# One half of a far maximum moved ahead of the guard in VectorE's order

## What was changed

In each slot VectorE takes columns 0 to 511 of the front unit's first tile before the guard of the mid unit; the other half of that tile's maximum stays behind the guard. Before, both halves stood behind it. No instruction is added or removed.

```diff
@@ -744,8 +744,10 @@
                 dve_row_low(dve, before[0])
             if mid:
                 dve_far_top(dve, *mid)
+            top(0, 0)
+            if mid:
                 dve_guard(dve, mid[0])
-            top(0)
+            top(0, 1)
             top(1)
             low(0)
             if mid:
```

## The program it belongs to

```python
def _cope(q, sim, pos_emb):
    G = sigmoid(sim)
    P = flip(cumsum(flip(G, -1), -1), -1)      # how far a key lies, in gates
    P = minimum(P, 63)
    E = einsum('bnc,ct->bnt', q, pos_emb)
    w = P - floor(P)
    return w * E[ceil(P)] + (1 - w) * E[floor(P)]

sim = einsum('bid,bjd->bij', q, k) * scale
sim = sim + _cope(q, sim, pos_emb)
out = einsum('bij,bjd->bid', softmax(sim, -1), v)
```

## Baseline

| | us |
|---|---|
| median of 3 runs | 3110.18 (3109.74 to 3110.99) |
| the profiled execution | 3111.83 |
| its span in the profile | 3110.2 |
| TensorE (PE) busy | 2894.3 (93%) |
| VectorE (DVE) busy | 2725.4 (88%) |
| ScalarE (ACT) busy | 2154.3 (69%) |
| GpSimd (POOL) busy | 684.3 (22%) |

### One profiled run, no edit

The page is one execution under the profiler, slowest core; times in us unless marked ns, Lnnn a source line. Parts: engine busy times, 40 slices in busy tenths (PEclk is TensorE's granted clock), DMA queues, the critical chain, the costliest instruction groups (busy, mean ns, idle before and its releaser), DMA issues. The chain is left out here.

```text
span 3110.2 us, 47293 instructions
## 1 busy us (share of the span) xinstructions
PE 2894.3 (93%) x11698; PEld 1734.5 (56%) x11698; DVE 2725.4 (88%) x5564; ACT 2154.3 (69%) x4246; POOL 684.3 (22%) x1160
## 2 busy tenths in 40 slices
PE   4599999999999999999999999999999998499998
PEld 4355555555555555555555555555555554255554
DVE  5499999999999999999999999999999999166666
ACT  2378878877777777777877777778877877133332
POOL 0022222222222222222222122222222222033333
PEclk8799999999999999999999999999999999799999
DMA  3322222222222222222222222222222220244442
GB/s 129 102 60 53 53 53 53 53 67 53 54 53 53 53 54 54 67 55 54 53 54 53 53 53 67 53 53 53 54 53 53 49 48 8 65 105 105 109 105 62
DMA packets 183269, 193.22 MB, mean 62 GB/s; under 512 B 20697, under 2 KB 123233, under 8 KB 181985
## 3 DMA queue, kind: packets, MB, share of 16 engines
q1 hardware_dynamic: 181472, 186.12, 24.9%
q0 software_dynamic: 1536, 4.20, 0.3%
HBM read 63.89 MB, written 25.69 MB: 29 GB/s over the span
## 5 line engine op out<-in xcount | busy, mean ns | idle before, releaser
L373 PE MATMUL n_pO<-n_pr,n_va 128*65 128x512 f32 x2048 | 1053.7, 596 | 27.6 <-ACT n_oraw L457 17.8
L451 ACT ACTIVATE n_pr<-n_pT 128x512 f32<-128x512 f32 x1024 | 614.0, 600 | 314.3 <-PE n_pT L359 257.1
L466 POOL TENSOR_TENSOR n_wX<-n_T,n_C 128x184 f32<-128x184 f32 x512 | 281.0, 549 | 1792.9 <-DVE n_T L503 1348.5
L336 PE MATMUL n_pS<-n_ks,n_qs 128*128 128x512 f32 x2048 | 601.4, 416 | 50.0 <-DVE n_fmax L496 21.6
L355 PE MATMUL n_pT<-n_qs,n_ks 128*128 128x512 f32 x1024 | 515.0, 584 | 0.0
L364 PEld LDWEIGHTS n_pT<-ident,n_zs 128*128 128x128 f32 x2048 | 247.2, 141 | 351.7 <-issue 351.3
L336 PEld LDWEIGHTS n_pS<-n_ks,n_qs 128*128 128x128 f32 x2048 | 359.3, 190 | 146.4 <-issue 91.7
L520 DVE COPY_PREDICATED n_X<-n_low_bits,n_X 128x720 f32<-128x720 uint8 (+2 forms) x384 | 416.6, 1085 | 18.0
L520 DVE COPY_PREDICATED n_X<-n_high_bits,n_X 128x608 f32<-128x608 uint8 (+2 forms) x384 | 370.4, 965 | 23.2 <-ACT n_X L411 21.5
L373 PEld LDWEIGHTS n_pO<-n_pr,n_va 128*65 128x65 f32 x2048 | 264.4, 136 | 219.5 <-issue 92.6
L493 DVE TENSOR_REDUCE n_fmax<-n_pS 128x1 f32<-128x512 f32 x512 | 346.7, 677 | 12.1 <-PE n_pS L336 12.0
(11 more groups left out here) (133 smaller groups left out, 3742.4 us busy)
## 6 DMA issues: line engine op xcount, KB each, us to landing
n_ks<-n_hi SPq DMA_DIRECT2D x256, 128.0 KB, 2.4
n_ks<-n_lo SPq DMA_DIRECT2D x256, 128.0 KB, 2.4
n_qs<-n_hi SPq DMA_DIRECT2D x128, 128.0 KB, 2.3
n_qs<-n_lo SPq DMA_DIRECT2D x128, 128.0 KB, 2.4
attnT_scratch<-n_oraw SPq DMA_DIRECT2D x128, 128.0 KB
aT<-attnT_scratch SPq DMA_DIRECT2D x32, 512.0 KB, 4.5
rc<-recip_scratch SPq DMA_DIRECT2D x64, 256.0 KB, 8.9
n_wd<-in_L_attn_Wkv_dram SPq DMA_DIRECT2D x64, 128.0 KB, 2.4
```

The lines of the kernel that those rows point to most:

```text
L336: last = pe.matmul(m.pS[(s * NB + t) % 2][:, half * 512:half * 512 + 512], m.qs[pp][h][:, part * IW + t * 128:part * IW + (t + 1) * 128], ...
L373: pe.matmul(m.pO[0:DH + 1, 0:IW], m.va[pp][:, c, h, :], m.pr[c % RING][:, 0:IW], start=(c == 0), stop=(c == CHUNKS - 1)).then_inc(pv_done, 1)
L451: act.activation(m.pr[c % RING][:, 0:IW], m.pT[c % 2][:, 0:IW], ACT.Exp).then_inc(exp_done, 1)
L466: gp.tensor_tensor(wX[:, t, 0:W], T[:, t, :], C[:, t, 0:W], ALU.subtract).then_inc(w_made, 1)
```

## Expected

The prediction took TensorE to set the attention phase's pace, with VectorE nearly full. Seventeen shortened waits for k gave 3 to 7 us, of which it took 3 because of the later table: 3107 us, range 3094 to 3116.

## Timing with the edit

New time over old: 1.0056, so slower.

| | before | with the change |
|---|---|---|
| median, us (6 runs each) | 3110.59 (3107.86 to 3114.03) | 3128.61 (3124.20 to 3132.14) |
| ratio to before | | 1.0056 (95% interval 1.0043 to 1.0069) |
| profiled execution, us | 3111.83 | 3124.82 |

The change makes the kernel 18 us slower.

The account below looks back on a forecast made before the run.

Parts of the forecast that it names:

- no change as its likeliest case: Whole kernel: a time within 0.2% of before, chance 0.51, against 0.33 for faster and 0.16 for slower.
- What it said of the guard: VectorE's guard (L503), waiting 23.6 us for ScalarE's rounding: the moved 677 ns half maximum fills that wait, which vanishes.
- all behind it on VectorE comes up to 0.43 us sooner: VectorE after the guard: the guard ends some 0.25 us later, yet what follows starts up to 0.43 us earlier.
- what the later guard does to ScalarE: ScalarE behind the guard: its bytes are delayed, and thus the table, for which move 5 already waits 19.8 us.
- TensorE set it and VectorE's time mostly off its path: Attention phase: TensorE sets the pace, VectorE is nearly full, and little of VectorE's saving lies on TensorE's path.
- the 3 to 7 us that the prediction found on TensorE's path: TensorE's waits for k: low starts k's transfers sooner, seventeen waits shorten by 0.2 to 0.4 us each; 3 taken.
- the 26 us at most that it found on VectorE: VectorE's guard wait: filling it saves at most 23.6 us in the stretch, about 26 us over 128 units.
- TensorE had waited only 3.9 us for VectorE's maximum: TensorE in 2,300 us: this wait, against 19.1 and 17.6 us for ScalarE, supports TensorE setting the pace.
- The 3 to 7 us forecast from earlier transfers of k: The same gain on TensorE: waits for k of 10.2 us in 11 places, plus 6 more, shorten; 3 us taken.
- the waits without a recorded cause: TensorE: 5.9 us in 6 more places, taken for the same wait as the 10.2 us for k.
- The brake that the prediction named, a later table: Table behind ScalarE's bytes: the later guard delays it, so only 3 of the 3 to 7 us are taken.
- The strongest case against: ScalarE's bytes, exponentials and table: the later guard holds them 0.1 us in most units, TensorE feels it; 3120 us, slower 0.16.

## Review

### Why the prediction was wrong

The prediction had no change as its likeliest case, with a small gain: 3107 us, in a range of 3094 to 3116. The kernel took 3128.61 us, 0.56% more than before (interval 0.43% to 0.69%).

**The main cause.** GpSimd's fractions (differences between steps and positions, which the guard releases) ran into three instructions of VectorE behind the guard: low, a subtraction whose result goes out by a transfer, and high bits and low bits, which make the masks. Before, four maxima (0.68, 0.49, 0.68 and 0.49 us) stood on VectorE between the guard and low, about as long as four fractions take on GpSimd (from 1509.77 to 1511.81 us in one unit). The maxima read PSUM and kept their length beside GpSimd. With one of them moved ahead of the guard, in most units the third fraction met low and the fourth met high bits: on average low rose from 728 to 830 ns, high bits from 547 to 809, low bits from 530 to 590, 424 ns in a unit. With nothing but GpSimd held back by that one maximum, and the guard where it had been, the kernel took 3143.88 us, 33.4 more than before. With three of the four fractions cut to a column (which leaves out a part of the bias), so that nothing collided, the change made the kernel 9.7 us faster (3093.72 beside 3103.38 us). So of the change as it stands, some 10 us are gain and some 28 us loss by collision, if the two add up. They do so only roughly: the kernel in which GpSimd alone was held back has no earlier maximum to gain from, and lost 33 us.

The Trainium skill, SBUF — State Buffer, section "Who interferes with whom", says that a VectorE instruction with two SBUF inputs contends with a GpSimd instruction that reads SBUF, that `tensor_scalar` contends in its modes that use both ports, that `tensor_reduce` never does on this chip, and that whichever comes second blocks until the first is done. By that rule, the trace agrees: low (two inputs, 0.88 us instead of 0.68) and bits (0.85 instead of 0.53) were held, the maxima (679 ns beside 677) were not, and in one unit a fraction begun at 1520.18 us during low took 0.95 us. In which mode the bits ran, no run here shows. Each was held some 0.13 us less than the records of the two instructions overlap, so a block for the whole of the other instruction is not quite what the trace shows.

**The sum: what was left out.** The prediction let only waits move and gave VectorE's instructions their old lengths, without a reason. What it said of the guard came about: VectorE's wait there fell from 23.6 to 3.4 us. The step that failed is the next one, that all behind it on VectorE comes up to 0.43 us sooner. It puts at nothing what GpSimd does to the instructions behind the guard; this term measured 424 ns in a unit, 54 us over 128 units. The prediction followed what the later guard does to ScalarE, but not GpSimd, the other engine that the guard releases, though each fraction waits for it by name (`T_ready`). GpSimd's busy share, 22%, gave no sign of this; what counted was which VectorE instructions it ran beside.

**What sets the pace.** The prediction had TensorE set it and VectorE's time mostly off its path. VectorE's time was not off the path: where only GpSimd was held back, VectorE's three instructions grew, TensorE's wait for VectorE's maximum rose from 3.9 to 20.8 us in a stretch of 2,300 us, and the kernel took 33.4 us more. The table adds up, for one unit, the means of low, high bits and low bits, and the idle time of VectorE ahead of the guard, of the table's first move and of the others that changed (200 to 2500 us; idle time over the number of units), and takes 128 units. The last column is against the kernel before as measured beside each (3110.59, 3110.48 or 3108.71 us):

| kernel | instructions + idle in a unit, us | against before, x128, us | measured against before, us |
|---|---|---|---|
| before | 1.805 + 0.391 = 2.196 | | |
| with the change | 2.229 + 0.141 = 2.370 | +22.3 | +18.0 |
| before, GpSimd held back by one maximum | 2.281 + 0.181 = 2.462 | +34.0 | +33.4 |
| before, one fraction cut | 1.756 + 0.413 = 2.169 | -3.5 | -4.8 |
| with the change, one fraction cut | 1.924 + 0.256 = 2.180 | -2.0 | -3.9 |
| before, three fractions cut | 1.747 + 0.415 = 2.162 | -4.4 | -5.3 |
| with the change, three fractions cut | 1.750 + 0.326 = 2.076 | -15.4 | -15.0 |

The sums come within 4.3 us of every measured difference, so these few places of VectorE hold what changed. With the change VectorE's instructions grew by 0.424 us in a unit, and its waits gave back only 0.250. But work and waits of any engine fill its time, whichever engine sets the pace, so the table alone does not show that VectorE does. Which one sets it once nothing collides stays open: the 9.7 us gained there are more than the 3 to 7 us that the prediction found on TensorE's path, and less than the 26 us at most that it found on VectorE.

That TensorE had waited only 3.9 us for VectorE's maximum did not mean that VectorE had room: with the change that wait rose to 16.3 us, and TensorE's busy slices were nines in both kernels.

**The gain on TensorE's path.** The 3 to 7 us forecast from earlier transfers of k came about where nothing collided: TensorE's recorded wait for k fell from 10.8 to 5.6 us in 2,300, and with the waits without a recorded cause, which the prediction counted as the same, from 14.3 to 7.6. The whole gain there was 9.7 us; that the rest of it came the same way is not shown. The brake that the prediction named, a later table, showed too: VectorE's idle time at the guard fell by 21 us, and its idle time further on grew by 11, of that 3.5 us at the table. With the change as it stands the recorded wait for k stayed about what it was (10.2 before, 9.8 after); that low took longer may be why, and no run shows it by itself.

**The strongest case against.** It was 3120 us by a late guard that holds ScalarE. The sign and nearly the size were right, but by luck, for the mechanism was not: with the change and three fractions cut, ScalarE waited 47.4 us for the guard, as long as with the change alone (47.2), and the kernel was 9.7 us faster than with the cut alone.

### What to carry to other kernels

Before moving an instruction across one that releases other engines, list all the engines it releases, and what VectorE will be doing while they run: an engine with a low busy share can still lengthen the instructions that it meets. Here four maxima that read PSUM were the cover for GpSimd's work on SBUF, and taking one out of the cover cost more than the wait it filled. When the mean of an untouched instruction rises, look in the timeline for what began just before it on the other engines.

### What the runs showed of the hardware

The collision holds up both sides in turn. In one unit low went from 0.68 to 0.88 us behind the third fraction, the fourth fraction then took 0.95 us, begun behind low, and high bits took 0.85 us, against 0.53, behind the fourth fraction. The records of the two engines overlap by 0.34, 0.58 and 0.45 us in these three places, and the instructions grew by 0.20, about 0.45 and 0.32 us: each time some 0.13 us less than the overlap.

How long an instruction takes can hang more on its place than on its size. Cut to one column, the fourth fraction had a mean of 583 ns with the change, where it began beside low, and of 194 ns in the order of before. The groups of GpSimd, with the change and then without:

```profile
L470 POOL TENSOR_TENSOR n_vX<-n_C,n_T 128x1 f32<-128x1 f32 x117 | 68.2, 583 | 0.0
```

```profile
L470 POOL TENSOR_TENSOR n_vX<-n_C,n_T 128x1 f32<-128x1 f32 x117 | 22.7, 194 | 0.0
```
